# A three-level attention kernel: K's transpositions placed between the two projections of a pair, their copies ahead of the squares

## Chip, cores, metric

One NeuronCore of a Trainium2 chip runs the whole program. The metric is the device time of one execution in microseconds, as the median of several runs. The smaller the better.

## What is computed

The reference updates a residual x of 256 rows of 256 numbers three times, each time by a sub-layer applied to the layer-normalised x:

```python
x = x + xattn(ctx, layernorm(x), mask, ...)   # 16 heads of 64; keys: 4096 context rows and the 256 latents
x = x + attn(layernorm(x), ...)               # linear (random feature) attention over the 256 rows
x = x + ffn(layernorm(x), ...)                # 8 experts, top 2, and a shared one
```

Only the first is touched by the change. Cut to what matters:

```python
xn = layernorm(ctx, g_x, b_x);  ln = layernorm(latents, g_l, b_l)
q = ln @ Wq;  k, v = split(concat([xn, ln]) @ Wkv)      # per head of 64
sim = (rmsnorm(q) * scale) @ rmsnorm(k).T
out = (softmax(sim) @ v) @ Wout + bout
```

## The kernel before

**Tiling.** Cross-attention makes four passes over all keys, each for four heads (two pairs `j` of two heads `c`). A pass has 34 tiles of 128 keys, so there are 136 steps `n`. They are worked off in 68 rounds `m`, each with a pair of steps: in round m, with e = 2m, the program projects steps e+2 and e+3, transposes K of steps e and e+1 and computes their scores, and weights V for steps e-2 and e-1. In the first pass a round also normalises and transposes two further context tiles (`statistics`, `offset`, `center`, `transpose_z`, `gain`, `rest`). The linear attention and the experts follow after it.

**What one step goes through.** `project` (L343) on TensorE is six matmuls of 512 columns into the bank `kv_ps[n % 2]`, half K and half V: fp32 numbers are split in a first part and a remainder, three products for each half of the contraction. ScalarE squares the K half (`square`, L532) and stores V (`keep_v`, L539). VectorE sums the squares (`mean_square`, L704), POOL raises the four sums to the power -1/2 (`root`, L815), VectorE scales K into `kn` (`scale_k`, L681). One round later TensorE transposes it (`transpose_k`, L386, two transpositions that show as four matmuls for a pair of steps) into `kt_ps(n)`, which is the bank `s_ps[0][n % 2]`, also the bank of two score tiles of even steps. ScalarE copies the first part (`keep_kt`, L546), VectorE makes the remainder (`kt_rest`, L710). TensorE makes the scores (`scores`, L394), ScalarE the exponentials (`weights`, L552, two of 512 columns a step), VectorE sums them (`add_weights`, L690), TensorE weights V with them (`weight_v`, L410).

**Order.** Each engine works off an order that is written out by hand, one loop over m for each (TensorE L451, ScalarE L588, VectorE L764, POOL L869). Semaphores tie them. Those that matter here:

- `project(n)` waits for `kn_done` and `v_kept` of step n-2, whose bank it takes.
- `transpose_k(n)` waits for `kn_done` of step n, and for the exponential of step e-2 that read its bank: the first one for step e, the second one for step e+1.
- `scores` of either step waits until the remainders of both steps are there (`kt_lo`).
- `scale_k(n)` waits for POOL's root and for `v_kept`.

In three rounds of the run VectorE also has `qt_rest` (L676, the transposed queries of the next pass), and in six, two behind each of the first three passes, `normalise` (L714, a reciprocal and a product; it stands at the end of a round and delays the sums of the following one). `project_out` (L432, eight matmuls) follows some rounds later. ScalarE runs `weights_hi` and `queries_hi`, POOL `weights_lo` and `queries_lo`, once a pass.

Of the kernel before, what the change touches and what calls it, by code (L numbers as in the profile page):

```python
# [163 lines left out]
def part_products(nc, out, stationary, moving, kd=KD):  # L164

    terms = [(k, s, m) for k in range(kd) for s, m in ((0, 0), (0, 1), (1, 0))]
    for n, (k, s, m) in enumerate(terms):
        last = nc.tensor.matmul(out, stationary(k, s), moving(k, m), start=n == 0, stop=n == len(terms) - 1)  # L168
    return last
# [9 lines left out]
def attention(nc, sem, a, x_res, ident, ones, neg_half, fw, ew):  # L179
# [7 lines left out]
    with ExitStack() as ctx:  # L187
# [60 lines left out]
        def exists(n):  # L248
            return 0 <= n < STEPS
# [16 lines left out]
        def ended(m):  # L266

            g = (m + 1) // NU - 1
            return g if 0 <= g < NPASS and (g + 1) * NU - 1 == m else None
# [72 lines left out]
        def _(pe):  # L342
            def project(n):  # L343
                g, t, b = n // NT, n % NT, n % 2
                if t == 0:
                    pe.wait_ge(w_lo, g + 1)
                if n == 0:
                    pe.wait_ge(w_lo_first, 1)
                if g == 0:
                    pe.wait_ge(xn_lo, t // 2 + 1)  # L350
                if n >= 2:
                    pe.wait_ge(kn_done, n - 1)
                    pe.wait_ge(v_kept, n - 1)
                part_products(nc, kv_ps[b][:].rearrange("p s n -> p (s n)"), lambda k, s: xn[:, t, k, s, :],
                              lambda k, s: w_quad[g % 2][:, k, s, :]).then_inc(kv_done, 1)
# [30 lines left out]
            def transpose_k(n):  # L386
                pe.wait_ge(kn_done, n + 1)
                if n >= 2:
                    pe.wait_ge(exp_done, 2 * (n - n % 2 - 2) + 1 + n % 2)
                for j in range(2):  # L390
                    last = nc.tensor.transpose(kt_ps(n)[:, j * P:(j + 1) * P], kn[n % 2][:, j].rearrange("p c d -> p (c d)"), ident[:])  # L391
                last.then_inc(kt_done, 1)
# [39 lines left out]
            def project_out(g):  # L432
                pe.wait_ge(wout_in, 16 * (g + 1))
                pe.wait_ge(out_kept, 2 * (g + 1))
                for i in range(QT):
                    for j in range(2):
                        last = nc.tensor.matmul(o_ps[g % 2][:, i, :], heads_out[:, j, i * P:(i + 1) * P], wout[:, j, :],
                                                start=j == 0, stop=j == 1)
                last.then_inc(y_done, 1)
# [10 lines left out]
            transpose_q(0)  # L450
            for m in range(STEPS // 2 + 1):  # L451
                e = 2 * m
                for n in (e + 2, e + 3):
                    if exists(n):
                        project(n)
                if ended(m - 6) is not None:
                    project_out(ended(m - 6))
                for n in (e, e + 1):
                    if exists(n):
                        transpose_k(n)  # L460
                for t in range(1, NPASS):
                    if m == query_pair(t, 0):
                        project_q(t)
                    if m == query_pair(t, 1):
                        transpose_q(t)
                if m + 3 < NU:
                    transpose_z(m + 3)
                for n in (e - 2, e - 1):
                    if exists(n):
                        weight_v(n)  # L470
                if ended(m - 2) is not None:
                    totals(ended(m - 2))
                for n in (e, e + 1):
                    if exists(n):
                        scores(n)
# [10 lines left out]
        def _(act):  # L486
# [45 lines left out]
            def square(n):  # L532
                act.wait_ge(kv_done, n + 1)
                if n >= 2:
                    act.wait_ge(ss_done, n - 1)
                nc.scalar.activation(k_sq[n % 2][:].rearrange("p j c d -> p (j c d)"), kv_ps[n % 2][:, 0, :], ACT.Square,  # L536
                                     scale=DH ** -0.5).then_inc(sq_done, 1)
# [8 lines left out]
            def keep_kt(n):  # L546
                act.wait_ge(kt_done, n + 1)
                if n >= 2:
                    act.wait_ge(s_done, 2 * (n - 1))
                nc.scalar.activation(kt[n % 2][:, 0, :], kt_ps(n), ACT.Copy).then_inc(kt_hi, 1)  # L550
# [37 lines left out]
            for m in range(STEPS // 2 + 1):  # L588
                e = 2 * m
                for n in (e - 2, e - 1):  # L590
                    if exists(n):
                        weights(n)
                for t in range(1, NPASS):
                    if m == query_pair(t, 2):
                        keep_qt(t)
                if ended(m - 2) is not None:
                    keep_sums(ended(m - 2))
                if exists(e + 2):
                    square(e + 2)
                for n in (e, e + 1):  # L600
                    if exists(n):
                        keep_kt(n)
                if exists(e + 2):
                    keep_v(e + 2)
                    square(e + 3)
                    keep_v(e + 3)
                if m + 3 < NU:
                    gain(m + 3)
                if m + 4 < NU:
                    center(m + 4)  # L610
                for t in range(1, NPASS):
                    if m == query_pair(t, -3):
                        queries_hi(t)
                    if m == query_pair(t, 0):
                        square_q(t)
                if m % NU == NU - 6 and m // NU < NPASS - 1:
                    weights_hi(m // NU + 1)
# [3 lines left out]
        def _(dve):  # L621
# [82 lines left out]
            def mean_square(n):  # L704
                dve.wait_ge(sq_done, n + 1)
                if n >= 2:
                    dve.wait_ge(rms_done, n - 1)
                nc.vector.reduce_sum(k_ss[n % 2][:], k_sq[n % 2][:], AX_X).then_inc(ss_done, 1)  # L708

            def kt_rest(n):  # L710
                dve.wait_ge(kt_hi, n + 1)
                nc.vector.tensor_tensor(kt[n % 2][:, 1, :], kt_ps(n), kt[n % 2][:, 0, :].bitcast(F32), ALU.subtract).then_inc(kt_lo, 1)  # L712
# [51 lines left out]
            for m in range(STEPS // 2 + 1):  # L764
                e = 2 * m
                for t in range(1, NPASS):
                    if m == query_pair(t, 1):
                        scale_q(t)
                    if m == query_pair(t, 2):
                        qt_rest(t)  # L770
                if exists(e - 2):
                    add_weights(e - 2, 0)
                if m + 2 < NU:
                    rest(m + 2)
                if exists(e - 2):
                    add_weights(e - 2, 1)
                    add_weights(e - 1, 0)
                if exists(e + 2):
                    mean_square(e + 2)
                for n in (e, e + 1):  # L780
                    if exists(n):
                        kt_rest(n)
                if m + 4 < NU:
                    statistics(m + 4)
                if exists(e - 2):
                    add_weights(e - 1, 1)
                if exists(e + 2):
                    scale_k(e + 2)
                    mean_square(e + 3)
                if m + 4 < NU:  # L790
                    offset(m + 4)
                    center(m + 4)
                if exists(e + 2):
                    scale_k(e + 3)
                for t in range(1, NPASS):
                    if m == query_pair(t, 0):
                        mean_square_q(t)
                if m == 2:
                    dve.wait_ge(bout_in, 16)
                    dve.wait_ge(z_first, 1)  # L800
                    dve.wait_ge(z_second, 1)
                    nc.vector.tensor_tensor(x_res[:], x_res[:], bout[:].unsqueeze(1).to_broadcast([P, QT, D]), ALU.add).then_inc(bout_added, 1)
                    dve.wait_ge(bout_added, 1)
                for j in range(2):
                    if ended(m - 3 - j) is not None:
                        normalise(ended(m - 3 - j), j)
                if ended(m - 6) is not None:
                    add_out(ended(m - 6))
# [709 lines left out]
```

## Time and profile before

| | |
|---|---|
| median of 3 runs | 696.93 us (696.83 to 700.95) |
| profiled execution, own time | 700.55 us |
| its span, first to last instruction | 698.8 us |
| outside the span | 1.75 us |
| mean granted TensorE clock | 0.985 |
| busy: TensorE / VectorE / ScalarE / POOL | 669.7 / 501.0 / 417.0 / 235.1 us |

The span is what the trace covers; the device time is 1.75 us more. Busy time is summed by engine; a matmul's end is modelled, so busy TensorE time says little of its rate. PE stands for TensorE, PEld for its weight loads, DVE for VectorE, ACT for ScalarE, POOL for GpSimd, SP for the DMA queue.

### The profile page before, as it was taken

The numbers are of one execution on the slowest core, as the hardware profiler recorded it, in microseconds if no ns is written. First come the engines' busy times: TensorE is split into PE (matmuls) and PEld (weight loads), VectorE is DVE, ScalarE is ACT, GpSimd is POOL, SyncE is SP. The second block draws the span as 40 slices with busy tenths as digits, with TensorE's granted clock in tenths as the row PEclk, the third lists the DMA queues.
The fourth block names the chain that finished last, engine by engine and source line by source line (L and its number), as shares of the span: only waits on it lengthen the run. The fifth ranks groups of instructions, "written<-read, shape, count | busy, mean of one in ns | idle before, by whom it ended". The sixth has DMA issues, their size and how long they took to land. (4 is left out here: it accounts for less than half of the span.)

```text
span 698.8 us, 14535 instructions
## 1 busy us (share of the span) xinstructions
PE 669.7 (96%) x5220; PEld 537.6 (77%) x5220; DVE 501.0 (72%) x979; ACT 417.0 (60%) x879; POOL 235.1 (34%) x218
## 2 busy tenths in 40 slices
PE   8899999899999999999999999999999997999997
PEld 8677776677777777767767777777766886899997
DVE  4889988776877686686767768776775627867674
ACT  5788888566566666656666566465663303474651
POOL 3643455422223343222334222223220023355640
PEclk9999999999999999999999999999999979899999
DMA  5201530100000000000000000000003005256400
GB/s 162 62 31 33 193 113 1 46 1 1 1 17 16 2 31 1 2 1 16 2 1 1 1 1 1 16 3 1 1 1 114 7 1 178 71 189 216 166 27 15
DMA packets 26131, 30.50 MB, mean 44 GB/s; under 512 B 4169, under 2 KB 23762, under 8 KB 26066
## 3 DMA queue, kind: packets, MB, share of 16 engines
q1 hardware_dynamic: 25250, 28.86, 12.7%
q8 instruction: 39, 0.64, 0.4%
q10 hardware_dynamic: 816, 0.79, 0.3%
q14 instruction: 26, 0.21, 0.1%
HBM read 29.38 MB, written 0.26 MB: 42 GB/s over the span
## 5 line engine op out<-in xcount | busy, mean ns | idle before, releaser
L819 POOL TENSOR_TENSOR k_rms<-k_ss,neg_half 128x4 f32<-128x4 f32 x136 | 136.9, 1007 | 312.8 <-DVE k_ss L708 312.8
L558 ACT ACTIVATE probs<-s_ps,minus_bound 128x512 f32<-128x512 f32 x272 | 164.4, 687 | 90.7 <-PE s_ps L405 90.7
L168 PE MATMUL kv_ps<-w_quad,xn 128*128 128x512 f32 x816 | 210.2, 405 | 2.2 <-issue 2.2
L702 DVE SCALAR_TENSOR_TENSOR probs_sum<-probs,tile_mask,probs_sum 128x512 f32<-128x512 f32 x264 | 192.3, 764 | 4.9 <-ACT probs L558 4.6
L168 PEld LDWEIGHTS kv_ps<-w_quad,xn 128*128 128x128 f32 x816 | 148.0, 189 | 44.7 <-issue 6.9
L418 PE MATMUL o_ps<-probs,v 128*64 128x256 f32 x1088 | 132.6, 385 | 0.8 <-ACT probs L558 0.7
L405 PEld LDWEIGHTS s_ps<-q_parts,kt 64*128 64x128 f32 x1632 | 101.2, 185 | 36.3 <-issue 20.0
L405 PE MATMUL s_ps<-q_parts,kt 64*128 64x256 f32 x1632 | 115.1, 287 | 9.5 <-DVE kt L712 9.5
L686 DVE SCALAR_TENSOR_TENSOR kn<-k_rms,kv_ps 128x256 f32<-128x256 f32 x136 | 56.6, 416 | 67.7 <-POOL k_rms L819 66.9
L418 PEld LDWEIGHTS o_ps<-probs,v 128*64 128x64 f32 x1088 | 71.9, 136 | 41.9 <-issue 10.8
L550 ACT ACTIVATE kt<-s_ps 128x256 fp32r<-128x256 f32 x136 | 44.8, 382 | 62.4 <-PE s_ps L391 62.2
L712 DVE TENSOR_TENSOR kt<-s_ps,kt 128x256 fp32r<-128x256 f32 x136 | 51.0, 416 | 33.2 <-ACT kt L550 33.2
L543 ACT ACTIVATE v<-kv_ps,tile_mask 128x256 f32<-128x256 f32 x136 | 66.3, 487 | 0.0
L708 DVE TENSOR_REDUCE k_ss<-k_sq 128x4 f32<-128x256 f32 x136 | 55.8, 410 | 1.7 <-ACT k_sq L536 1.7
L536 ACT ACTIVATE k_sq<-kv_ps 128x256 f32<-128x256 f32 x136 | 54.1, 398 | 1.8 <-PE kv_ps L168 1.8
L391 PE MATMUL s_ps<-ident,kn 128*128 128x128 f32 x272 | 41.2, 273 | 0.6 <-ACT probs L558 0.6
L391 PEld LDWEIGHTS s_ps<-ident,kn 128*128 128x128 f32 x272 | 33.7, 140 | 10.0 <-issue 1.0
L1417 DVE CAST e_act_p<-e_act_f 128x1024 fp32r<-128x1024 f32 x18 | 17.7, 984 | 26.9 <-PE e_y_ps L1325 26.5
L1373 ACT ACTIVATE e_act_f<-e_h_ps,e_b_now 128x256 f32<-128x256 f32 x72 | 27.6, 483 | 5.6 <-DVE e_act_p L1419 2.9
L1271 POOL TENSOR_TENSOR e_w_second<-w_raw,e_w_second 128x2048 fp32r<-128x2048 f32 x4 | 21.4, 5358 | 24.1 <-ACT e_w_second L1357 20.3
L1271 POOL TENSOR_TENSOR w_first<-w_raw,w_first 128x2048 fp32r<-128x2048 f32 x4 | 21.6, 5407 | 23.5 <-ACT w_first L1357 23.5
L168 PE MATMUL e_h_ps<-e_zp,w_first 128*128 128x256 f32 x240 | 28.9, 280 | 0.4 <-DVE e_zp L1441 0.4
(190 smaller groups left out, 687.9 us busy)
## 6 DMA issues: line engine op xcount, KB each, us to landing
w_raw<-in_ffn_W SPq DMA_DIRECT2D x18, 1024.0 KB, 5.2
rows<-in_ctx SPq DMA_DIRECT2D x8, 512.0 KB, 4.2
w_raw<-in_L_xattn_Wkv SPq DMA_DIRECT2D x6, 256.0 KB, 3.3
wout<-in_L_xattn_Wout SPq DMA_DIRECT2D x4, 256.0 KB, 2.6
wq_raw<-in_L_xattn_Wq SPq DMA_DIRECT2D x3, 256.0 KB, 2.8
w_raw<-in_L_xattn_Wkv ACTq DMA_DIRECT2D x2, 256.0 KB, 5.2
wq_raw<-in_L_xattn_Wq ACTq DMA_DIRECT2D x1, 256.0 KB, 3.9
x_res<-in_x SPq DMA_DIRECT2D x1, 256.0 KB, 3.5
```

What stands on the lines that cost most here:

```text
L168: last = nc.tensor.matmul(out, stationary(k, s), moving(k, m), start=n == 0, stop=n == len(terms) - 1)
L391: last = nc.tensor.transpose(kt_ps(n)[:, j * P:(j + 1) * P], kn[n % 2][:, j].rearrange("p c d -> p (c d)"), ident[:])
L405: last = nc.tensor.matmul(s_ps[b][c][:, j, :], kt[b][half, s, j * P:(j + 1) * P], q_parts[g % 2][half, j, m, :], start=t == 0, stop=t == 2)
L418: last = nc.tensor.matmul(o_ps[g % 2][c * DH:(c + 1) * DH, j, :], v[n % V_RING][:, j, c, :], probs[n % P_RING][:, j, c, :], start=t == 0 a ...
L536: nc.scalar.activation(k_sq[n % 2][:].rearrange("p j c d -> p (j c d)"), kv_ps[n % 2][:, 0, :], ACT.Square, scale=DH ** -0.5).then_inc(sq_ ...
L543: nc.scalar.activation(v[n % V_RING][:].rearrange("p j c d -> p (j c d)"), kv_ps[n % 2][:, 1, :], ACT.Copy, scale=tile_mask[:, t:t + 1]).t ...
L558: nc.scalar.activation(probs[n % P_RING][:, :, c, :], s_ps[n % 2][c][:], ACT.Exp, bias=minus_bound[:]).then_inc(exp_done, 1)
L686: nc.vector.scalar_tensor_tensor(kn[n % 2][:], k_rms[n % 2][:].unsqueeze(3).to_broadcast([P, 2, 2, DH]), 1.0 / RMS_FLOOR, kv_ps[n % 2][:, ...
L702: nc.vector.scalar_tensor_tensor(total, probs[n % P_RING][:, :, c, :], seen, total, ALU.mult, ALU.add).then_inc(sum_done, 1)
L708: nc.vector.reduce_sum(k_ss[n % 2][:], k_sq[n % 2][:], AX_X).then_inc(ss_done, 1)
L712: nc.vector.tensor_tensor(kt[n % 2][:, 1, :], kt_ps(n), kt[n % 2][:, 0, :].bitcast(F32), ALU.subtract).then_inc(kt_lo, 1)
L819: nc.gpsimd.tensor_tensor(k_rms[n % 2][:].rearrange("p i c -> p (i c)"), k_ss[n % 2][:].rearrange("p i c -> p (i c)"), neg_half[:, 0:4], A ...
```

## The change

Nothing is added or taken away; three of the written orders change. On TensorE `transpose_k` of both steps moves between `project(e + 2)` and `project(e + 3)`, and thereby also ahead of `project_out`. On ScalarE both `keep_kt` move ahead of `square(e + 2)`, on VectorE both `kt_rest` ahead of `mean_square(e + 2)`. POOL's order and the DMAs stay as they are.

```diff
@@ TensorE
                 e = 2 * m
-                for n in (e + 2, e + 3):
-                    if exists(n):
-                        project(n)
-                if ended(m - 6) is not None:
-                    project_out(ended(m - 6))
+                if exists(e + 2):
+                    project(e + 2)
                 for n in (e, e + 1):
                     if exists(n):
                         transpose_k(n)
+                if exists(e + 3):
+                    project(e + 3)
+                if ended(m - 6) is not None:
+                    project_out(ended(m - 6))
@@ ScalarE
-                if exists(e + 2):
-                    square(e + 2)
                 for n in (e, e + 1):
                     if exists(n):
                         keep_kt(n)
+                if exists(e + 2):
+                    square(e + 2)
@@ VectorE
-                if exists(e + 2):
-                    mean_square(e + 2)
                 for n in (e, e + 1):
                     if exists(n):
                         kt_rest(n)
+                if exists(e + 2):
+                    mean_square(e + 2)
```

## Rows read from the trace of the kernel before

**Rows 1.** Waits of the whole run: engine, line, releaser, us in total, times, longest

```profile
DVE kn L686 <- POOL k_rms L819: 66.9, 67, 1.1
...
PEld s_ps L405 <- DVE kt L712: 16.3, 16, 2.5
```

**Rows 2.** Timeline, one round from 264 us: start, us, what ran, idle before it

```profile
264.45 2.42 ACT L558 ACTIVATE probs<-s_ps,minus_bound 128x512 f32<-128x512 f32 x4 [1.43 <-PE s_ps L405]
...
264.97 3.05 PE L168 MATMUL kv_ps<-w_quad,xn 128*128 128x512 f32 x12
...
267.86 0.60 PE L391 MATMUL s_ps<-ident,kn 128*128 128x128 f32 x4
268.28 0.66 ACT L550 ACTIVATE kt<-s_ps 128x256 fp32r<-128x256 f32 x2 [1.13 <-PE s_ps L391]
...
268.39 1.95 PE L418 MATMUL o_ps<-probs,v 128*64 128x256 f32 x16
268.69 0.76 DVE L712 TENSOR_TENSOR kt<-s_ps,kt 128x256 fp32r<-128x256 f32 x2 [0.98 <-ACT kt L550]
...
270.27 1.70 PE L405 MATMUL s_ps<-q_parts,kt 64*128 64x256 f32 x24
...
271.89 3.03 PE L168 MATMUL kv_ps<-w_quad,xn 128*128 128x512 f32 x12
```

**Rows 3.** Timeline of PE from the second projection matmul of the next round

```profile
272.23 2.46 PE L168 MATMUL kv_ps<-w_quad,xn 128*128 128x512 f32 x10
```

**Rows 4.** Timeline of PE where a projection follows the transpositions

```profile
133.93 0.60 PE L391 MATMUL s_ps<-ident,kn 128*128 128x128 f32 x4
134.28 1.67 PE L168 MATMUL o_ps<-wq,xn 128*128 128x256 f32 x12
135.88 0.87 PE L418 MATMUL o_ps<-probs,v 128*64 128x256 f32 x6
```

**Rows 5.** Timeline, one round of the first pass, from 81 us

```profile
81.44 2.40 ACT L558 ACTIVATE probs<-s_ps,minus_bound 128x512 f32<-128x512 f32 x4
...
84.73 0.41 DVE L708 TENSOR_REDUCE k_ss<-k_sq 128x4 f32<-128x256 f32 x1
...
85.06 0.74 DVE L712 TENSOR_TENSOR kt<-s_ps,kt 128x256 fp32r<-128x256 f32 x2
85.22 1.01 POOL L819 TENSOR_TENSOR k_rms<-k_ss,neg_half 128x4 f32<-128x4 f32 x1 [3.55 <-DVE k_ss L708]
...
85.72 0.74 DVE L637 BATCH_NORM_STATS2 stats<-rows 128x6 f32<-128x256 f32 x2
...
86.83 0.62 POOL L835 TENSOR_SCALAR var_eps<-mean_var 128x2 f32<-128x2 f32 x1 [0.61 <-DVE mean_var L644]
...
88.99 0.67 ACT L558 ACTIVATE probs<-s_ps,minus_bound 128x512 f32<-128x512 f32 x1
```

**Rows 6.** Timeline of POOL at 26.6 us, VectorE idle

```profile
26.61 0.22 POOL L835 TENSOR_SCALAR var_eps<-mean_var 128x2 f32<-128x2 f32 x1 [0.72 <-DVE mean_var L644]
```

**Rows 7.** POOL's powers of K, by source line: ns min/median/max

```profile
L819 POOL TENSOR_TENSOR k_rms<-k_ss,neg_half x136: 1005/1007/1014, 19.4 to 516.2; 128x4 f32<-128x4 f32 x136
```

**Rows 8.** Timeline of the round in which Q^T is kept, 151 to 155 us

```profile
151.86 0.41 DVE L708 TENSOR_REDUCE k_ss<-k_sq 128x4 f32<-128x256 f32 x1
...
152.99 1.68 PE L405 MATMUL s_ps<-q_parts,kt 64*128 64x256 f32 x24 [0.95 <-DVE kt L712]
153.51 0.41 DVE L686 SCALAR_TENSOR_TENSOR kn<-k_rms,kv_ps 128x256 f32<-128x256 f32 x1
...
154.60 3.03 PE L168 MATMUL kv_ps<-w_quad,xn 128*128 128x512 f32 x12
```

**Rows 9.** Timeline of PE, the scores behind a second normalisation

```profile
189.69 1.69 PE L405 MATMUL s_ps<-q_parts,kt 64*128 64x256 f32 x24 [1.01 <-DVE kt L712]
```

**Rows 10.** Timeline of PE, the scores at 128 us

```profile
127.91 1.91 PE L405 MATMUL s_ps<-q_parts,kt 64*128 64x256 f32 x24 [2.02 <-DVE kt L712]
```

**Rows 11.** A window around it: busy us by engine, granted clock, DMA

```profile
124.00:132.00 8.00, 5.98 (x46) 4.44 (x46) 6.88 (x13) 5.01 (x11) 3.00 (x3) 0.82 0.25 82
```

## Prediction

> **What bounds the kernel now.** I read the waits of the whole run first. Two of them touch the change: PEld sat 16.3 us in 16 places before the scores until VectorE had the remainders of K, and VectorE sat 66.9 us in 67 places until POOL had the root [rows 1]. The first is what the change could win, the second what it could disturb. Then I read one ordinary round engine by engine [rows 2, 3]. TensorE runs both projections from 264.97, the transpositions at 267.86, V at 268.39, the scores at 270.27 and the next projections at 271.89: 6.92 us with nothing between them but the step from one kind of matmul to the next. The remainders of K are ready at 268.69 + 0.76 = 269.45, 0.82 us before the scores take them. So in an ordinary round TensorE's own work is the bound, and copies that come earlier buy nothing. I count 45 of the 68 rounds of that kind. The others are the very first, twelve more of the first pass, the one at 128 us, and the 3 + 2 x 3 rounds in which VectorE has the queries or a normalisation to do as well.
>
> **Ordinary rounds.** The first matmul of a round takes 272.23 - 271.89 = 0.34 us, the others (2.89 - 0.34) / 11 = 0.232 [rows 2, 3]. In the new order project(e+2) is over 0.34 + 5 x 0.23 = 1.50 after 264.97, at 266.47. The transpositions need the first and the second exponential of step e-2. These start at 264.45 and 0.58 later, take 0.69 each, and are seen by TensorE 0.1 later: 265.2 and 265.8. Both are there 0.6 us early or more, as is kn(e+1), for which project(e+3) waited at the same place anyway. If they were late, project(e+3), V and the scores, all queued behind, would be late with them. On ScalarE the copies would start behind the exponentials at 266.87 and be done by 267.6, on VectorE by about 268.2 in place of 269.45; the scores still start at 270.27. The square waits for two copies instead of the copies for it, some 0.6 us; V(e+2), queued behind, waited for both before too.
>
> What is left is the seam: the run of projections is cut, and a projection now follows the transpositions and precedes V. The trace has this twice, where project_q stands there [rows 4]. From the transpositions to V it takes 0.53 us without project_q [rows 2] and 135.88 - 133.93 = 1.95 with it, so twelve matmuls of 256 columns cost 1.42, or 0.118 each, both seams among it. 256 columns at 2.4 GHz are 0.107: an excess of 0.011 each. In a plain run of 512 columns the excess is 0.232 - 0.213 = 0.019. So the seams cost nothing that can be told from a matmul's own overhead. Bounds: 0 to the whole excess, 12 x 0.011 = 0.13 a round, over 66 rounds 0 to +8.7 us. I take 0, since these rows have the very sequence. It cannot well be a gain, as no matmul is left out.
>
> **The first pass, m = 1 to 12: +0.6 us.** A round takes 88.99 - 81.44 = 7.55 us from exponential to exponential, more than TensorE needs, so another chain sets it [rows 5]: the exponentials, three sums, the sum of squares, the remainders and the statistics on VectorE without a gap, then var_eps and its root on POOL, the offset, z on ScalarE, and again the exponentials. The change swaps the sum of squares with the two remainders in this chain. It is as long as before on VectorE. But the sum of squares starts 85.72 - 85.06 = 0.66 later, and with it POOL's root(e+2), which was over at 85.22 + 1.01 = 86.23 and now at 86.89. POOL begins var_eps at 86.83, after 0.61 us of idleness. The root, queued ahead of it, is now 0.66 - 0.61 = 0.05 us in its way: 12 rounds x 0.05 = +0.6. Bounds: 0 if POOL starts it with no loss, +0.12 a round (+1.4) if the usual delay of a wait comes on top.
> TensorE meets its new wait here: the second exponential is seen at 81.44 + 0.58 + 0.69 + 0.1 = 82.8, the transposition of e+1 starts then, and V follows 0.22 + 1.38 + 0.53 (with z's transpositions) later, so the scores begin 5.4 after 81.44 and the next exponential could start at about 6.5. The chain above lets it start at 7.55. The wait is hidden by 1.0 us; this is its cover.
>
> A rule speaks against this step. The Trainium skill, GPSIMD Engine Reference, 1. Specifications, says that POOL shares its access to SBUF with VectorE, and that VectorE instructions with two SBUF inputs contend. By that rule a root moved beside other work could take longer. The rows bear it out for var_eps, which takes 0.22 with VectorE idle and 0.62 beside it [rows 5, 6], and not for root, whose 136 cases lie within 1005 to 1014 ns [rows 7]. By the rule the sum would gain 0.4 a round in the first pass, by the rows nothing.
>
> **The round at 128 us: -0.3.** The scores wait 2.02 for the remainders, behind a sum and a remainder of xn that VectorE did slowly [rows 10]. With one sum of squares (0.33, the step from 84.73 to 85.06 [rows 5]) out of the way they start 0.33 earlier. After 0.6 and -0.3 TensorE is 0.3 us late at this point. The clock was at 0.82 of full speed in this stretch [rows 11], so part of it ran at 1.2 GHz, after those 2.0 us of idleness. In the new order TensorE still idles 1.9: the later transpositions take nothing from it because V moves with them by 0.3 at most. I count no change of the clock.
>
> **Three rounds with the queries, three with the second normalisation: +0.1 each.** Here lies the stall of rows 1. In the round at 152.99 the sum of squares starts at 151.86, the remainders at 152.19, the scores at 152.99 after 0.95 us of waiting [rows 8]. New: remainders at 151.86, done at 152.60, scores at 152.66, 0.33 earlier. But what is late next is kn. The sum of squares starts at 152.52 and ends at 152.93, root adds 0.08 + 1.01, so kn(e+2) runs from 154.05 to 154.47 where it ran at 153.51. The next projection could start at 152.66 + 1.61 = 154.27 and waits until 154.53; before it began at 154.60. The second one is worse: sum of squares at 154.38, root to 155.88, kn(e+3) done at 156.33. The transposition of e+1 needs it and would be ready at 154.53 + 1.50 + 0.22 = 156.25; it starts at 156.39. V then begins 0.14 + 1.55 later, at 158.08, where it began at 154.60 + 2.87 + 0.53 = 158.00. So a win of 0.33 at the scores is given back a round later: +0.08. The round before the second normalisation loses its stall of 0.29, yet root is no longer covered by the remainders: between two normalisations VectorE's chain grows by 0.53, as much as it started earlier. The second one [rows 9] then goes as above. Bounds for each of the six: -0.33, if kn is not late, to +0.2. Sum +0.5.
> project_out, three times, moves 1.4 us behind the transpositions. It waits for nothing late; the load of Wout that SP issues behind it has a whole pass of time.
>
> **Sum.** 0.6 - 0.3 + 0.5 = +0.8 us. Against the profiled execution, 700.55 becomes 701.35. The runs before lie at 696.83, 696.93 and 700.95, so the profiled one belongs with the slowest, 3.6 us over the median; the difference is the same at either. I forecast 696.93 + 0.8 = 697.7.
>
> **Rivals.**
> *The stall is won (faster).* The scores of the six rounds start 0.33 earlier, the three 0.29 go, and kn is early enough: -6 x 0.33 - 3 x 0.29 = -2.9, or 694.0. In full, if all 16 places of rows 1 lost their wait apart from the seam of 0.39 that every round shows, 16.3 - 16 x 0.39 = 10.1, or 686.8. For it: in ordinary rounds kn(e+3) is done some 0.55 earlier. Against it: VectorE is the busy engine in those rounds and its work stays the same.
> *The seam costs (slower).* If cutting the projections brings a load that is not hidden, as at the first matmul of a round (0.34 for 0.232), 66 x 0.11 = +7.3 in 66 rounds, or 704.2 and with the +0.8 705.0. It decides over one per cent from 0.09 us a round. For it: every change of kind now shows such a step. Against it: rows 4.
> *POOL becomes the bound (slower).* root takes 0.4 more beside VectorE in the twelve rounds: +4.8 more, 702.5. Against it: rows 7.
> *The change does nothing at all:* 696.9, inside the forecast.
>
> **Chances.** Forecast 0.72 (0 to +3 us, or a jump of the whole median to the level of 700.95), stall won in part 0.12, in full 0.04, seam 0.07, POOL 0.05. The range takes in 694.3 to 702.3: the cheap part of the first rival, and the upper level of the runs with the +0.8 and a little of the seam. A measurement of this kernel tells about 1% from no change. Faster by over 1% only if the stall is won in full, 0.05; slower by over 1% if the seam costs and the median jumps or nearly so, 0.07; within 1% 0.88.
>
> **What the profile after would show.** Ordinary rounds still 6.9 us apart, the transpositions 1.5 behind the first projection, remainders done 2 us before the scores. In the first pass rounds of 7.60, and no idleness of POOL before var_eps. In the six rounds a wait before the scores that is shorter by a third of a microsecond, and a new wait before a projection or a transposition for kn. Rounds of 7.0 or more everywhere would prove me wrong by the seam, a next projection that starts right behind the earlier scores would prove me wrong on kn.

## The result, and the profile after

The changed kernel takes 709.03 us (median of 4 runs, 707.31 to 709.36), the kernel before beside it on the same chip 698.94 (4 runs, 696.83 to 702.62). The ratio is 1.0134, with a 95% interval of 1.0079 to 1.0188: slower by 1.3%, and beyond the upper end of the forecast range. The profiled executions, 707.31 and 700.55 us with spans of 705.6 and 698.8, show only 6.8 of it. By the last round of cross-attention, though, the changed one is 10.6 behind (531.00 against 520.42), and the later stages give 3.8 back. In them the clock was down to 1.2 GHz for longer in the kernel before, as the windows at the end of this section show. Other executions of the kernel before, at 695.1 to 697.0 us, have a mean granted clock of 0.992 to 0.995, the profiled one has 0.985. The 10.6 is what has to be explained.

From here on every line number of the changed kernel behind L457 is one higher than before: the root is L820, kn L687, the sum of squares L709, the sum of exponentials L703, the remainders L713.

**Waits of the whole run**, as in [rows 1]:

```profile
DVE kn L687 <- POOL k_rms L820: 115.9, 122, 1.1
...
PEld s_ps L405 <- DVE kt L713: 12.7, 14, 1.8
...
PE kv_ps L168 <- DVE kn L687: 6.4, 11, 0.6
```

The wait before the scores went from 16.3 to 12.7 us. In its place stand 115.9 us on VectorE for the root, 122 times where it was 66.9 in 67, and a new wait of TensorE before a projection: 6.4 us in 11 places, the matmuls' own record of it. The next row says why.

**The root by source line**, as in [rows 7]:

```profile
L820 POOL TENSOR_TENSOR k_rms<-k_ss,neg_half x136: 1005/1009/1449, 19.6 to 526.8; 128x4 f32<-128x4 f32 x136
```

The longest is now 1449 ns. The grouped view has a mean of 1182 for the 136, and one by one 54 of them take 1.45 us: the even step of each round from the thirteenth on, 54 of 54. None of the other 82 takes over 1.02.

**One ordinary round**, as in [rows 2, 3] (start, length, what ran, idle before it):

```profile
270.03 1.65 PE L168 MATMUL kv_ps<-w_quad,xn 128*128 128x512 f32 x6
...
271.52 0.60 PE L391 MATMUL s_ps<-ident,kn 128*128 128x128 f32 x4
...
271.87 1.63 PE L168 MATMUL kv_ps<-w_quad,xn 128*128 128x512 f32 x6
...
273.45 0.75 DVE L713 TENSOR_TENSOR kt<-s_ps,kt 128x256 fp32r<-128x256 f32 x2
...
274.11 0.41 DVE L709 TENSOR_REDUCE k_ss<-k_sq 128x4 f32<-128x256 f32 x1
274.44 0.74 DVE L703 SCALAR_TENSOR_TENSOR probs_sum<-probs,tile_mask,probs_sum 128x512 f32<-128x512 f32 x1
274.60 1.45 POOL L820 TENSOR_TENSOR k_rms<-k_ss,neg_half 128x4 f32<-128x4 f32 x1 [3.51 <-DVE k_ss L709]
...
275.31 1.70 PE L405 MATMUL s_ps<-q_parts,kt 64*128 64x256 f32 x24
276.08 0.42 DVE L687 SCALAR_TENSOR_TENSOR kn<-k_rms,kv_ps 128x256 f32<-128x256 f32 x1 [0.90 <-POOL k_rms L820]
```

TensorE goes as forecast: transpositions 271.52 - 270.03 = 1.49 behind the projection, the second projection, V, the scores at 275.31, 6.91 behind the last ones and 1.1 after the remainders are done (273.45 + 0.75 = 274.20). The seam costs nothing that shows. The remainders start later than forecast, as VectorE has three sums of exponentials ahead of them (from 271.46 to 273.53). VectorE's part is the news. The sum of squares at 274.11 is now followed by the sum of exponentials at 274.44, where it was followed by the remainders. POOL starts the root 0.16 us after that sum began, takes 1.45, and kn waits 0.90 for it. This round has 0.4 us to spare for it.

**The second of the three rounds with the queries** (the scores of the first are in [rows 8]):

```profile
244.30 0.75 DVE L713 TENSOR_TENSOR kt<-s_ps,kt 128x256 fp32r<-128x256 f32 x2
244.97 0.41 DVE L709 TENSOR_REDUCE k_ss<-k_sq 128x4 f32<-128x256 f32 x1
...
245.11 1.69 PE L405 MATMUL s_ps<-q_parts,kt 64*128 64x256 f32 x24 [0.25 <-DVE kt L713]
245.29 0.75 DVE L703 SCALAR_TENSOR_TENSOR probs_sum<-probs,tile_mask,probs_sum 128x512 f32<-128x512 f32 x1
245.46 1.45 POOL L820 TENSOR_TENSOR k_rms<-k_ss,neg_half 128x4 f32<-128x4 f32 x1 [4.81 <-DVE k_ss L709]
...
246.94 0.42 DVE L687 SCALAR_TENSOR_TENSOR kn<-k_rms,kv_ps 128x256 f32<-128x256 f32 x1 [0.90 <-POOL k_rms L820]
...
247.42 1.66 PE L168 MATMUL kv_ps<-w_quad,xn 128*128 128x512 f32 x6 [0.62 <-DVE kn L687]
...
248.81 0.42 DVE L687 SCALAR_TENSOR_TENSOR kn<-k_rms,kv_ps 128x256 f32<-128x256 f32 x1 [1.12 <-POOL k_rms L820]
248.92 0.81 PE L391 MATMUL s_ps<-ident,kn 128*128 128x128 f32 x4
```

The scores wait only 0.25 and start 7.58 after those before them, where it was 7.90: the win that I had counted. Then kn(e+2) starts at 246.94, TensorE stands for 0.62 before the first projection, kn(e+3) comes at 248.81, and the transposition of e+1 is late as well. The next scores start at 252.92, 7.81 later; before it was 6.91. And that is not the end of it. One round on POOL has the remainder of the next weights:

```profile
255.58 2.41 POOL L827 TENSOR_TENSOR w_quad<-w_raw,w_quad 128x1024 fp32r<-128x1024 f32 x1
...
255.99 2.56 DVE L703 SCALAR_TENSOR_TENSOR probs_sum<-probs,tile_mask,probs_sum 128x512 f32<-128x512 f32 x1
```

The one sum of exponentials that starts beside it takes 2.56 in place of 0.74 us. It did so before, too (2.56 is the longest of the 264 there), but in rounds of 6.94 and 6.91. Now VectorE is late already, so this round takes 7.66 and the next again 7.82.

**The scores behind the second normalisation**, as in [rows 9]:

```profile
191.57 1.69 PE L405 MATMUL s_ps<-q_parts,kt 64*128 64x256 f32 x24 [1.08 <-DVE kt L713]
```

The wait is no shorter: 1.08 us, before 1.01. In the round before it the stall is gone (6.90 where it was 7.20), but kn(e+3) comes late, the reciprocal and the sums behind it start late, and so these scores stand 8.86 behind the last ones where they stood 7.96. The next round takes 9.54 for 8.62.

**Where the 10.6 us came**, by the start of the scores in each timeline:

| round | before | after | difference | what lies between |
|---|---|---|---|---|
| 0 | 25.63 | 26.78 | +1.15 | start of the run |
| 11 | 109.22 | 110.37 | +1.15 | first pass: 0 |
| 14 | 137.76 | 137.68 | -0.08 | the round at 128 us and its neighbours: -1.23 |
| 19 | 174.53 | 175.81 | +1.28 | the first round with the queries (16); rounds 15 and 17 take 0.7 more each: +1.36 |
| 22 | 198.31 | 201.11 | +2.80 | a second normalisation: +1.52 |
| 31 | 263.36 | 268.40 | +5.04 | a round with the queries and the three behind it: +2.2 |
| 39 | 322.50 | 329.21 | +6.71 | normalisation: +1.64 |
| 48 | 387.48 | 396.50 | +9.02 | queries: +2.28 |
| 56 | 446.64 | 457.20 | +10.56 | normalisation: +1.51 |
| 67 | 520.42 | 531.00 | +10.58 | ordinary rounds: 0 |

The five sets behind round 19 make 1.52 + 1.64 + 1.51 + 2.21 + 2.28 = 9.16. (The rounds 23 to 27, 32 to 36 and 40 to 44 add 0.02 or 0.03 each time.) The 1.15 at the start isn't the change's. TensorE ran at 0.79 of full clock there in this execution and at 1.00 in the one before; of two runs below of one program, tensor_only and tensor_only_again, the first has 0.79 there and its first scores at 26.93, the second 1.00 and 25.70.

**One round of the first pass**, as in [rows 5]:

```profile
82.23 2.40 ACT L559 ACTIVATE probs<-s_ps,minus_bound 128x512 f32<-128x512 f32 x4
...
86.20 0.41 DVE L709 TENSOR_REDUCE k_ss<-k_sq 128x4 f32<-128x256 f32 x1
...
86.69 1.01 POOL L820 TENSOR_TENSOR k_rms<-k_ss,neg_half 128x4 f32<-128x4 f32 x1 [4.21 <-DVE k_ss L709]
...
87.67 0.59 POOL L836 TENSOR_SCALAR var_eps<-mean_var 128x2 f32<-128x2 f32 x1
...
89.80 0.67 ACT L559 ACTIVATE probs<-s_ps,minus_bound 128x512 f32<-128x512 f32 x1
```

From exponential to exponential 89.80 - 82.23 = 7.57 us, before 7.55. POOL has no idleness before var_eps, as forecast, and var_eps starts 5.44 behind the exponential where it started 5.39, the 0.05 that I had computed. But it ends at 88.26 = 82.23 + 6.03, and before at 87.45 = 81.44 + 6.01: 0.07 us after a sum of exponentials in both cases. Starting later, it waited less.

**The windows of the clock** (start:end, length, busy us of PE, PEld, DVE, ACT, POOL with counts, the granted clock, DMA share, GB/s), after and then before:

```profile
20.00:28.00 8.00, 7.30 (x44) 5.91 (x46) 6.53 (x23) 4.87 (x11) 5.15 (x11) 0.79 0.07 22
124.00:132.00 8.00, 5.96 (x53) 4.36 (x52) 6.12 (x9) 5.76 (x13) 4.19 (x3) 1.00 0.31 98
562.00:572.00 10.00, 9.47 (x71) 7.97 (x69) 7.48 (x10) 3.82 (x3) 1.22 (x2) 1.00 0.01 2
572.00:584.00 12.00, 11.87 (x63) 10.22 (x64) 1.81 (x5) 0.84 (x2) 4.21 (x1) 0.86 0.00 0
```

```profile
562.00:574.00 12.00, 12.00 (x50) 10.77 (x50) 1.80 (x4) 0.00 (x0) 2.84 (x1) 0.57 0.00 0
```

At 128 us the clock did not fall (1.00, [rows 11] 0.82). The scores there waited 1.37 us and not 2.02 [rows 10]; the rounds 12 to 14 together take 27.31 us where they took 28.54. In the last stretch the kernel before had 0.57, so most of it ran at 1.2 GHz; the changed one 1.00 and 0.86.

### The profile page after: what moved, and what is told of

Its sections match the earlier page's. It is cut to its first block and busy times, and to the rows that moved or that the text cites. A ratio compares the mean times of both kernels' runs of the same rounds, so it can differ in the third digit from the quotient of the medians.

```text
span 705.6 us, 14536 instructions
## 1 busy us (share of the span) xinstructions
PE 670.1 (95%) x5220; PEld 528.0 (75%) x5220; DVE 503.1 (71%) x979; ACT 423.2 (60%) x879; POOL 258.2 (37%) x218
## 5 line engine op out<-in xcount | busy, mean ns | idle before, releaser
L820 POOL TENSOR_TENSOR k_rms<-k_ss,neg_half 128x4 f32<-128x4 f32 x136 | 160.8, 1182 | 308.0 <-DVE k_ss L709 308.0
L168 PE MATMUL kv_ps<-w_quad,xn 128*128 128x512 f32 x816 | 224.6, 411 | 8.7 <-DVE kn L687 6.4
L703 DVE SCALAR_TENSOR_TENSOR probs_sum<-probs,tile_mask,probs_sum 128x512 f32<-128x512 f32 x264 | 192.5, 766 | 3.6 <-ACT probs L559 3.4
L168 PEld LDWEIGHTS kv_ps<-w_quad,xn 128*128 128x128 f32 x816 | 143.7, 189 | 43.2 <-DVE kn L687 9.1
L687 DVE SCALAR_TENSOR_TENSOR kn<-k_rms,kv_ps 128x256 f32<-128x256 f32 x136 | 57.2, 421 | 116.3 <-POOL k_rms L820 115.9
L709 DVE TENSOR_REDUCE k_ss<-k_sq 128x4 f32<-128x256 f32 x136 | 55.9, 411 | 0.0
L551 ACT ACTIVATE kt<-s_ps 128x256 fp32r<-128x256 f32 x136 | 46.8, 390 | 9.4 <-PE s_ps L391 8.3
L713 DVE TENSOR_TENSOR kt<-s_ps,kt 128x256 fp32r<-128x256 f32 x136 | 51.1, 418 | 0.2
L391 PE MATMUL s_ps<-ident,kn 128*128 128x128 f32 x272 | 46.8, 279 | 2.5 <-ACT probs L559 2.0
```

The costliest lines, as they stand in the source:

```text
L687: nc.vector.scalar_tensor_tensor(kn[n % 2][:], k_rms[n % 2][:].unsqueeze(3).to_broadcast([P, 2, 2, DH]), 1.0 / RMS_FLOOR, kv_ps[n % 2][:, ...
L703: nc.vector.scalar_tensor_tensor(total, probs[n % P_RING][:, :, c, :], seen, total, ALU.mult, ALU.add).then_inc(sum_done, 1)
L820: nc.gpsimd.tensor_tensor(k_rms[n % 2][:].rearrange("p i c -> p (i c)"), k_ss[n % 2][:].rearrange("p i c -> p (i c)"), neg_half[:, 0:4], A ...
```

## The experiments

Three theories stood at the start. **A, contention:** the even root takes 1.45 us because it runs beside a VectorE instruction that reads two operands in SBUF, the fourth sum of exponentials of the round (`add_weights(e - 1, 1)`: exponentials and running total, called the last sum below); kn is late behind it where VectorE is late anyway. **B, lost cover:** the root would be late even at 1.01, because the remainders no longer run while it does. **C, order:** TensorE's or ScalarE's new order costs by itself. An overview first; the last column tells how many of the 136 roots took over 1.1 us.

| kernel | median us | ratio to before, 95% | scores of round 67 | long roots |
|---|---|---|---|---|
| before | 696.95 to 700.9 | 1 | 520.42 | 0 |
| changed | 709.03 | 1.0134 (1.0079 to 1.0188) | 531.00 | 54 even |
| squares_first | 696.79 | 0.9970 (0.9940 to 1.0000) | 517.99 | 0 |
| tensor_only | 693.78 | 0.9937 (0.9909 to 0.9965) | 516.54 | 0 |
| vector_only | 731.41 | 1.0476 (1.0422 to 1.0531) | 551.58 | 54 even |
| sum_from_psum | 700.05 | 1.0024 (0.9996 to 1.0051) | 521.58 | 12 odd |
| tensor_sum_early | 705.58 | 1.0115 (1.0072 to 1.0159) | 528.02 | 66 even |
| sum_later | 708.11 | 1.0136 (1.0097 to 1.0175) | 530.34 | 66 odd |
| tensor_vector | 708.74 | 1.0154 (1.0108 to 1.0199) | 530.65 | 54 even |
| tensor_squares_early | 693.79 | 0.9933 (0.9902 to 0.9963) | 515.52 | 54 odd |
| queries_late | 690.22 | 0.9859 (0.9823 to 0.9895) | 513.25 | 54 odd |
| tensor_only_again | 693.50 | 0.9904 (0.9867 to 0.9940) | 515.68 | 0 |

**squares_first.** The changed kernel with VectorE's order as before.

```diff
+                if exists(e + 2):
+                    mean_square(e + 2)
                 for n in (e, e + 1):
                     if exists(n):
                         kt_rest(n)
-                if exists(e + 2):
-                    mean_square(e + 2)
```

> The changed kernel with VectorE's order alone as before: the sum of squares of step e+2 ahead of the two remainders. Theory A (POOL's root takes 1.45 us in place of 1.01 where it runs beside VectorE's sum of exponentials, and kn is late behind it): all roots back at 1.01, the rounds of 7.8 to 8.9 us behind the queries and the normalisations gone, 697 to 700 us. Theory B (the root has lost the remainders that covered it, whatever it lasts): the same, 697 to 700. Theory C (TensorE's cut projections or the copies on ScalarE cost the time): it stays at 707 to 710.

696.79 us: the whole loss is gone with this one swap, and C falls as its cause. The roots are back at 1.01:

```profile
L820 POOL TENSOR_TENSOR k_rms<-k_ss,neg_half x136: 1007/1008/1016, 19.4 to 513.3; 128x4 f32<-128x4 f32 x136
```

The rounds behind the queries take 6.89, 6.90 and 6.91 again.

```profile
245.78 0.41 DVE L709 TENSOR_REDUCE k_ss<-k_sq 128x4 f32<-128x256 f32 x1
246.11 0.74 DVE L713 TENSOR_TENSOR kt<-s_ps,kt 128x256 fp32r<-128x256 f32 x2
246.77 0.74 DVE L703 SCALAR_TENSOR_TENSOR probs_sum<-probs,tile_mask,probs_sum 128x512 f32<-128x512 f32 x1
```

Here the last sum starts 0.66 behind the first remainder, when the root of the sum of squares of 245.78 has been running for 0.5 us, and the root takes 1.01. So it is not enough that the two overlap. This will matter below.

**tensor_only.** The kernel before with TensorE's new order alone.

```diff
-                for n in (e + 2, e + 3):
-                    if exists(n):
-                        project(n)
-                if ended(m - 6) is not None:
-                    project_out(ended(m - 6))
+                if exists(e + 2):
+                    project(e + 2)
                 for n in (e, e + 1):
                     if exists(n):
                         transpose_k(n)
+                if exists(e + 3):
+                    project(e + 3)
+                if ended(m - 6) is not None:
+                    project_out(ended(m - 6))
```

> The kernel before with TensorE's order alone changed. Theories A and B: nothing of note, 697 to 700 us, ordinary rounds 6.91. Theory C: 3 to 10 us slower than before, with a stretch that is longer in each ordinary round or in the first pass.

693.78 us, less than expected: this third of the change makes the kernel faster. The wait before the scores fell to 9.6 us in 11 places:

```profile
PEld s_ps L405 <- DVE kt L713: 9.6, 11, 2.2
```

The scores of [rows 9] stand 7.10 behind the last ones where they stood 7.96, and so in the other two second normalisations (3 x 0.86 = 2.6); the three rounds ahead of them take 6.90 for 7.20; the rounds 12 to 14 take 26.72 for 28.54. A repetition with other company (tensor_only_again) gave 693.50, the same:

> TensorE's new order alone once more, with more rounds: 0.4 to 0.9 per cent faster than before, 692 to 695 us.

squares_first and tensor_only differ in ScalarE's order alone, and the first is 3.0 us slower. Its scores behind the second normalisations stand 7.76, 7.81 and 7.75 behind the last ones, against 7.10: 2.0 us of it.

```profile
188.14 1.69 PE L405 MATMUL s_ps<-q_parts,kt 64*128 64x256 f32 x24 [0.78 <-DVE kt L713]
```

With the squares ahead of the copies VectorE's sum of squares starts 1.99 us ahead of the scores (178.90 against 180.89 in tensor_only), with the copies first 1.34 (179.04 against 180.38): VectorE goes into the normalisation with a smaller lead.

**vector_only.** The kernel before with VectorE's new order alone (the diff of squares_first, the other way round).

> The kernel before with VectorE's order alone changed: the remainders, whose copies still come late, ahead of the sum of squares. Theory A: roots of even steps at 1.45 again, and kn even later than in the changed kernel, since the remainders wait for copies: 709 to 725 us. Theory B: slower too, but with roots at 1.01 or with 1.45 and no kn late behind them. Theory C: 697 to 700.

731.41 us, more than the 709 to 725 of theory A. The 54 even roots take up to 1.448 us, and now every ordinary round is longer, 7.33 in place of 6.91:

```profile
344.93 1.44 POOL L819 TENSOR_TENSOR k_rms<-k_ss,neg_half 128x4 f32<-128x4 f32 x1 [4.11 <-DVE k_ss L708]
...
348.28 0.42 DVE L686 SCALAR_TENSOR_TENSOR kn<-k_rms,kv_ps 128x256 f32<-128x256 f32 x1 [1.12 <-POOL k_rms L819]
...
348.75 1.68 PE L168 MATMUL kv_ps<-w_quad,xn 128*128 128x512 f32 x6 [0.22 <-DVE kn L686]
```

The remainders come at the old, late time, so the sum of squares, queued behind them, is late in all rounds. kn(e+3) starts at 348.28, and TensorE waits 0.22 for it before the second projection. By round 67 it is 31 us behind. How much of the 0.42 a round is the long root was not separated. In the changed kernel, with the earlier transpositions, ordinary rounds are back at 6.91, so the two parts of the change must be read together.

**sum_from_psum.** The changed kernel, in which the last sum of a round takes its second operand from PSUM. It leaves out the running total of that part of the denominators, so its result is not that of the reference. The sum's length stays 0.74 us, and VectorE's order too. Where B is right this changes nothing; where A is right the even root is back at 1.01.

```diff
+                elif c == 1 and n % 2 == 1 and exists(n + 3):
+                    dve.wait_ge(v_kept, n + 4)
+                    nc.vector.scalar_tensor_tensor(total, probs[n % P_RING][:, :, c, :], seen, kv_ps[(n + 3) % 2][:], ALU.mult, ALU.add).then_inc(sum_done, 1)
```

> The changed kernel, in which the last sum of a round (head 1 of step e-1), the one beside the root, adds the bank of K and V of step e+2 in PSUM in place of its own total in SBUF: one operand from SBUF and not two, as many numbers. It leaves out the total of that part of the denominators. Theory A: roots of even steps at 1.01, about 0.45 less in each of the some 14 rounds that wait for kn, 701 to 704 us. Theory B: roots at 1.01 and yet 707 to 709, as the chain is as long without them. If sharing does not depend on the operands, roots stay at 1.45 and the time at 709.

700.05 us, a little under the 701 to 704 of theory A. In the round that answers to the one at 245 us of the changed kernel:

```profile
240.88 0.41 DVE L712 TENSOR_REDUCE k_ss<-k_sq 128x4 f32<-128x256 f32 x1
...
241.02 1.68 PE L405 MATMUL s_ps<-q_parts,kt 64*128 64x256 f32 x24 [0.61 <-DVE kt L716]
241.21 0.74 DVE L704 SCALAR_TENSOR_TENSOR probs_sum<-probs,tile_mask,kv_ps 128x512 f32<-128x512 f32 x1
241.37 1.01 POOL L823 TENSOR_TENSOR k_rms<-k_ss,neg_half 128x4 f32<-128x4 f32 x1 [6.23 <-DVE k_ss L712]
...
242.41 0.42 DVE L687 SCALAR_TENSOR_TENSOR kn<-k_rms,kv_ps 128x256 f32<-128x256 f32 x1 [0.46 <-POOL k_rms L823]
...
242.89 1.66 PE L168 MATMUL kv_ps<-w_quad,xn 128*128 128x512 f32 x6 [0.19 <-DVE kn L687]
```

The same sum, 0.74 us at the same place, 0.16 ahead of the root, and the root takes 1.01. 54 of 54 even ones behind the first pass are within 1006 to 1009 ns. var_eps shows the same in the round at 86 us: it starts at 86.70 beside such a sum (86.50 to 87.22) and takes 0.22 us, where it took 0.62 before. Twelve odd roots of the first pass take 1.17 to 1.18. They start while VectorE's `z<-rows,mean_var,rstd` (0.41 us, one tensor and two columns of numbers) has 0.31 us left, so a sum with two such operands is not the only neighbour that lengthens a root. TensorE's wait is 0.19 in place of 0.62. From round 19 to round 56 this kernel takes 274.71 us, the changed one 281.39, squares_first 270.73 and the kernel before 272.11. So of the 9.3 us between changed and before, the long root (A) accounts for 6.7 and VectorE's new order without it for 4.0; the other two parts of the change give 1.4 back. That the 4.0 is the lost cover (B) is the reading that remains, not one that a run shows by itself.

**tensor_sum_early.** TensorE's order alone, and the last sum put right behind the sum of squares, ahead of the remainders.

```diff
                     mean_square(e + 2)
+                if exists(e - 2):
+                    add_weights(e - 1, 1)
                 for n in (e, e + 1):
...
-                if exists(e - 2):
-                    add_weights(e - 1, 1)
```

> TensorE's new order alone, and on VectorE the last sum of a round moved up, right behind the sum of squares of step e+2 and ahead of the remainders. The root runs beside a sum with two operands in SBUF, though nothing of the change on VectorE is in it. Theory A: roots of even steps at 1.45 in all rounds after the first pass, kn later by up to 0.3 us in the late rounds and the remainders by 0.66, 696 to 701 us against 694 of TensorE's order alone. Theory B (only the lost cover counts): the roots stay at 1.01.

705.58 us, more than expected. All 66 even roots with such a sum are long now, those of the first pass too, though the remainders stand behind the sum here:

```profile
86.51 0.41 DVE L709 TENSOR_REDUCE k_ss<-k_sq 128x4 f32<-128x256 f32 x1
...
86.84 0.74 DVE L703 SCALAR_TENSOR_TENSOR probs_sum<-probs,tile_mask,probs_sum 128x512 f32<-128x512 f32 x1
...
87.00 1.45 POOL L820 TENSOR_TENSOR k_rms<-k_ss,neg_half 128x4 f32<-128x4 f32 x1 [3.55 <-DVE k_ss L709]
```

The expectation left out two things. The sum now stands ahead of the statistics, in the chain that sets the first pass: rounds of 7.82 in place of 7.57, 2.8 us in all. At 128 us its scores waited 2.38 (before 2.02), the clock was at 0.79 from 132 to 140 us, and the rounds 12 to 14 took 29.41 where tensor_only had 26.72.

**sum_later.** The changed kernel with the last sum behind kn(e+2) and the sum of squares of e+3.

```diff
-                if exists(e - 2):
-                    add_weights(e - 1, 1)
                 if exists(e + 2):
...
                     mean_square(e + 3)
+                if exists(e - 2):
+                    add_weights(e - 1, 1)
```

> The changed kernel with the last sum of a round behind kn of step e+2 and the sum of squares of e+3. Theory A: the long roots move from the even steps to the odd ones, kn(e+2) comes 0.44 us earlier and kn(e+3) when it did, so the wait before the first projection shrinks and that before the transpositions grows, 705 to 709 us. If the long roots came of anything but the neighbour, they stay with the even steps.

708.11 us. No even root is long and 66 odd ones are: the long root goes where the sum goes.

```profile
246.38 1.66 PE L168 MATMUL kv_ps<-w_quad,xn 128*128 128x512 f32 x6 [0.18 <-DVE kn L687]
246.57 0.75 DVE L703 SCALAR_TENSOR_TENSOR probs_sum<-probs,tile_mask,probs_sum 128x512 f32<-128x512 f32 x1
246.74 1.45 POOL L820 TENSOR_TENSOR k_rms<-k_ss,neg_half 128x4 f32<-128x4 f32 x1 [0.86 <-DVE k_ss L709]
...
248.69 0.44 PE L391 MATMUL s_ps<-ident,kn 128*128 128x128 f32 x2 [0.43 <-DVE kn L687]
```

The wait before the first projection is down to 0.18 from 0.62, and the one before the transposition of e+1 up to 0.43. Rounds of 7.81, 7.67 and 7.81 as in the changed kernel: the 0.44 can't be moved out of the way this way, since the odd root is on the path as well.

**tensor_vector.** The changed kernel with ScalarE's order as before.

```diff
+                if exists(e + 2):
+                    square(e + 2)
                 for n in (e, e + 1):
...
-                if exists(e + 2):
-                    square(e + 2)
                 if exists(e + 2):
                     keep_v(e + 2)
```

> The changed kernel with ScalarE's order as before, squares ahead of the copies. Theory A: roots of even steps at 1.45 as in the changed kernel. The copies come 0.3 us later and VectorE's sum of squares, now behind the remainders, no earlier: 707 to 712 us. If ScalarE's order had its own share in the loss, it falls to 703 to 706.

708.74 us, as the changed kernel: beside the other two parts ScalarE's order has no share in the loss. Where VectorE's order was as before it cost 3.0 us (squares_first against tensor_only).

**tensor_squares_early** and **queries_late**. The experiments pointed to TensorE's order without the swap on VectorE. The first one adds the sum of squares of e+3 ahead of the last sum and kn(e+2); the second also moves `qt_rest` to the end of VectorE's round.

```diff
+                if exists(e + 2):
+                    mean_square(e + 3)
                 if exists(e - 2):
...
                     scale_k(e + 2)
-                    mean_square(e + 3)
@@ queries_late adds
-                    if m == query_pair(t, 2):
-                        qt_rest(t)
...
+                for t in range(1, NPASS):
+                    if m == query_pair(t, 2):
+                        qt_rest(t)
```

> TensorE's new order alone, and on VectorE the sum of squares of step e+3 ahead of the last sum and of kn(e+2), so that its root follows the other at once. VectorE waited 1.1 us a round for that root. kn(e+3) comes 0.5 to 0.9 us earlier, VectorE leads by as much into the six late rounds: 690 to 694 us. Theory A: the roots of odd steps run beside the sum and take 1.45, which takes half of it back. If POOL's two roots in a row delay var_eps in the first pass, that costs 1.0 us in each of its rounds, and the time is 700 or more.

> The version with both squares early, and in it the remainder of the transposed queries at the end of VectorE's round in place of its start. In three rounds VectorE no longer stands waiting for ScalarE's copy of the queries with three sums behind it. Theory (VectorE's chain in the late rounds is what the scores wait for): the three rounds of 7.9 us become 6.9, 3 us less, 690 to 691.5 us where both squares early gave 693.8. If something else set them: 693 to 694.

693.79 and 690.22 us. In the first 54 odd roots are long and do no harm: the rounds behind a second normalisation take 6.91, but the three with the queries 7.9. In the second these take 6.91 too, and of the stall of [rows 1] 4.1 us are left:

```profile
PEld s_ps L405 <- DVE kt L713: 4.1, 6, 2.2
```

It beats both kernels, the one before by 1.4% (0.9859, 0.9823 to 0.9895).

## Why the prediction was wrong

**Right.** TensorE's own work bounds the ordinary rounds and they still take 6.91 us; the seam costs nothing. In the three rounds with the queries the scores start 0.32 earlier, and kn is what is late next. The round before the second normalisation loses its stall (7.20 to 6.90). The price of kn late in ordinary rounds, which I put at nothing, is nothing; in vector_only, without the earlier transpositions, it is not.

**The step that failed** is the one on three rounds with the queries and three with the second normalisation, the term of +0.1 each. It added "0.08 + 1.01" for the root. Each of the two kn's of a late round stands behind it; the even one took 1.45. I had the root from [rows 7], 136 cases within 9 ns, and took that for a constant of the operation. It was one of its neighbours. In no case of the kernel before does POOL start the root while a sum of exponentials is running: what follows the even sum of squares on VectorE is a remainder, with one of its operands in PSUM. The change puts the sum there. The condition for the price was in sight: var_eps took 0.62 for 0.22 in [rows 5, 6], and it starts there 0.17 us behind such a sum (86.66 in the same timeline). The Trainium skill, GPSIMD Engine Reference, 1. Specifications, has the condition in the rule that I had quoted: the two engines share their access to SBUF, and VectorE instructions with two SBUF inputs contend. sum_from_psum agrees with it: same place, same length, one operand in PSUM, 1.01 and not 1.45.

**The rival had the price but not the place.** "POOL becomes the bound" counted 0.4 for a root in the twelve rounds of the first pass. There the root stays at 1.01 (86.69 above), since the statistics with one operand follow the sum of squares. I asked of the root only where it is on the path, not what runs on VectorE when it starts. With 0.44 more for the even root my own sum for the six rounds would have been 0.08 + 0.44 = 0.5 each, 3 us in all, and still too low.

**Two further parts of the size.** A late round isn't followed by a good one: with 0.9 lost behind the queries, the round behind starts late, and so does the next, where POOL makes the remainder of the weights and one sum takes 2.56 us. I had looked at each of the six rounds by itself, and a set with the queries has three rounds of loss (0.90, 0.72 and 0.91 less the win of 0.32 = 2.2). The first set loses 0.69 in round 17, behind the queries, and 0.73 in round 15, ahead of them, which was not taken apart. Behind a normalisation "then goes as above" was wrong in kind: no win of 0.33 at the scores of [rows 9] but 0.90 lost there and 0.92 in the next round, less the 0.30 before. And VectorE's new order costs 4.0 us from round 19 to 56 even with roots of 1.01, by sum_from_psum against squares_first, where I had 0.5 in all.

**Smaller ones.** In ordinary rounds the remainders are done 1.1 us before the scores where I had 2: I had not counted the three sums ahead of them. ScalarE's new order delays the square, which I had seen (some 0.6 us) and given no price: it costs 3.0 us where VectorE keeps its order. The first pass gained nothing and lost nothing where I had +0.6: its 0.05 a round came, and went again into the wait of var_eps for the sum. At 128 us I had -0.3 and no change of the clock, with 1.9 us of idleness left; the scores waited 1.37, the clock stayed up, and it was -1.2. Why the neighbours of that round share the wait between them differently was not taken apart. "The stall is won" at 694.0 lies at what TensorE's part of the change does alone, 693.8, but 1.8 of that comes from the rounds 12 to 14, which the rival had not in its sum.

## What to carry to other kernels

The duration of an operation in a trace is that of the operation beside its neighbours: before an order on one engine is changed, look at what will run on the engine that it contends with, here VectorE and POOL, at the moment when the moved or uncovered operation starts. A long chain of small waits between VectorE and POOL that ordinary rounds absorb is paid in full in every round that is late for another reason, and again in the rounds behind it. When a change has three parts, time each by itself and in pairs, as they don't add up: here TensorE's part alone won 0.6 to 1.0%, VectorE's alone lost 4.8%, and ScalarE's cost 3.0 us beside TensorE's and nothing beside both.

## What the runs showed of the hardware

**A POOL instruction that starts while VectorE adds two operands from SBUF lasts longer by nearly the rest of that sum.** Wherever it started beside such a sum, the root took 1.01 plus the rest of the sum less 0.14 us: 0.475 us of the sum left, 1.34 (twelve cases in sum_later); 0.58 left, 1.45 (54 in the changed kernel, as many in vector_only, sum_later and tensor_squares_early); 0.684 left, 1.548 (one in tensor_sum_early). var_eps, 0.22 by itself, took 0.62 and 0.59 and ended 0.07 after the sum. Beside a sum with one operand in PSUM both took what they take alone, 1.01 and 0.22 (sum_from_psum), and beside the batch statistics, with one operand, the root took 1.01 or 1.02 (13 cases in the changed kernel). That looks like standing in line and not like sharing, though no run was made for it alone. The other way round, a sum that starts when the root has run for 0.5 us costs neither: 54 roots of 1007 to 1009 ns in squares_first, with 0.5 us of overlap.

**VectorE can be held up too.** In the changed kernel POOL's remainder of the weights runs from 255.58 to 257.99, the sum from 255.99 to 258.55: 2.56 us, ended 0.56 after POOL's, little less than its own 0.74.
